# Another order of the work within one step of a fused scan

## The diff under test

Five operations move within the pass of the loop. On TensorE, `exponent(n+1)` goes from behind the second transposes of the gated y to in front of the first half of the spectral product; the first of these transposes go between the third and the fourth quarter of y; `turn_bc(n+2)` goes in front of the second spectral half. On ScalarE, `exp_e` goes in front of the first copy of the transposed y. On VectorE, the layer norm's statistics go from behind the residual, for chunk n-3, to behind the gating of the next pass, for chunk n-4. On GpSimd, `make_m(n+1)` and the small steps of the layer norm's root go to other places, and the four `low` parts run together.

```diff
@@ -2051,8 +2051,6 @@
                     h.dma_start(out=wm[:, :].rearrange("p (k d) -> p k d", k=8),
                                 in_=dr["m_hbm"].rearrange("(k p) d -> p k d", p=128)
                                 ).then_inc(*wm_in.inc)
-                if 0 <= n - 4 < NC:
-                    ln.root(h, n - 4)
                 if n == 1:
                     h.wait_ge(*small[6](0))
                     h.tensor_scalar_mul(hb[:, :], hb[:, :], 0.5).then_inc(*hbd.inc)
@@ -2068,30 +2066,27 @@
                     h.wait_ge(*x_in[k % NX](k // NX))
                     h.tensor_scalar(x_of(k), x_of(k), rs1[:, k:k + 1], None,
                                     op0=ALU.mult).then_inc(*x_sc.inc)
+                if n + 1 < NC:
+                    make_m(n + 1)
+                if 0 <= k < NC:
                     h.wait_ge(*x_sc(k))
                     h.tensor_tensor(x_of(k), x_of(k), bnl[:, :], op=ALU.add).then_inc(*x_pre.inc)
+                if 0 <= n - 4 < NC:
+                    ln.root(h, n - 4)
 
 
                 if n + 1 < NC:
+                    h.wait_ge(*m_done(n + 1))
                     if n > 0:
                         h.wait_ge(*root(n - 1, 1))
-                    else:
-                        h.wait_ge(*m_done(0))
-                    if n == 1:
-                        h.wait_ge(*hbd(0))
                     if n >= 4:
                         h.wait_ge(*ln.rooted(n - 4, 2))
                     if n >= 5:
                         h.wait_ge(*x_b(n - 5))
                     if n >= 3:
                         h.wait_ge(*x_pre(n - 3))
-                    low(n + 1, 0)
-                    low(n + 1, 1)
-                    h.wait_ge(*s_lo(n + 1, 1))
-                    make_m(n + 1)
-                    h.wait_ge(*m_done(n + 1))
-                    low(n + 1, 2)
-                    low(n + 1, 3)
+                    for q in range(4):
+                        low(n + 1, q)
                     h.wait_ge(*s_lo(n + 1, 3))
                 if n < NC:
                     q = ss[:, n:n + 1]
@@ -2262,13 +2257,16 @@
                 if xt:
                     turn_round(("xt", n - 5, 0))
                     ln.turn(h, n - 5, 2, 1)
+                if nxt:
+                    exponent(n + 1)
                 if f:
                     spectral(n - 6, 0)
                 if n < NC:
                     y(n, 2)
-                    y(n, 3)
                 if 0 <= n - 1 < NC:
                     turn_g(n - 1, 0)
+                if n < NC:
+                    y(n, 3)
                 if o:
                     out_proj(n - 2, 0)
                 if n < NC - 1:
@@ -2276,8 +2274,6 @@
                     update(n, 1)
                 if 0 <= n - 1 < NC:
                     turn_g(n - 1, 1)
-                if nxt:
-                    exponent(n + 1)
                 if o:
                     out_proj(n - 2, 1)
                 if n < NC - 1:
@@ -2285,10 +2281,10 @@
                     update(n, 3)
                 if nl:
                     turn_t(n - 3)
+                if n + 2 < NC:
+                    turn_bc(n + 2)
                 if f:
                     spectral(n - 6, 1)
-                if n + 2 < NC:
-                    turn_bc(n + 2)
                 if nl:
                     nonlin(n - 3, 0)
                     nonlin(n - 3, 1)
@@ -2384,6 +2380,8 @@
                     h.activation(out=xl[:, (k % 2) * 1024:(k % 2) * 1024 + 1024],
                                  in_=ps[2][:, :].bitcast(BF16),
                                  func=AF.Identity).then_inc(*ln.copied.inc)
+                if n + 1 < NC:
+                    exp_e(n + 1)
                 if 0 <= n - 1 < NC:
                     turned(n - 1, 0)
                 if n + 1 < NC:
@@ -2397,8 +2395,6 @@
                     soft(n - 2, 0)
                 if 0 <= n - 1 < NC:
                     turned(n - 1, 1)
-                if n + 1 < NC:
-                    exp_e(n + 1)
                 if n == 0:
                     folds(9, 10)
                 if n < NC:
@@ -2565,6 +2561,8 @@
                 if n < NC:
                     gated(n, 2)
                     gated(n, 3)
+                if 0 <= n - 4 < NC:
+                    ln.stats(h, n - 4)
                 if nxt:
                     make_bw(n + 1)
                 if n < NC - 1:
@@ -2586,7 +2584,6 @@
                 if nl:
                     residual(n - 3, 0)
                     residual(n - 3, 1)
-                    ln.stats(h, n - 3)
 
 
 def build_program():
```

## What the kernel has to compute

```python
def step(h, inp):                                  # the scan over tokens
    dA_t, x_t, dt_t, B_t, C_t = inp
    h = h * dA_t[:, :, None, None] + einsum('bh,bhp,bn->bhpn', dt_t, x_t, B_t)
    return h, einsum('bhpn,bn->bhp', h, C_t)
y = ys + D * xs
y = y * silu(z)                                    # gating
y = y * rsqrt(mean(y * y) + 1e-05) * norm_w
y = y @ W_out
t = y / sqrt(1.0 + y * y)
x = t @ W_nl + b_nl + x_normed + x                 # residual
x = x + 0.5 * (real(ifft(fft(layernorm(x)) @ w)) + bias)   # spectral product
```

## Where the time went without the edit

| quantity | value |
| --- | --- |
| time of before, median of 3 runs (lowest, highest) | 4756.15 us (4595.47, 4781.61) |
| the profiled execution's own time | 4600.18 us |
| span of its slowest core (all eight cores) | 4598.6 us (4573.5 to 4598.6) |
| busy over the whole span: TensorE, VectorE, ScalarE, GpSimd | 92%, 38%, 33%, 30% |
| busy from 4050 to 4250 us: TensorE | 178.54 us of 200 |
| the same: VectorE, ScalarE, GpSimd | 129.96, 113.48, 157.92 us |
| granted TensorE clock in that stretch | 1.00 |

### Profiler output for the unedited kernel

One profiled execution on the slowest core, in us unless ns is written; L12 is line 12 of the kernel. 1 busy time (PEld: TensorE's weight loads), 2 busy tenths in 40 slices (PEclk: granted clock), 3 DMA queues, 4 the chain that ended last, 5 costly groups with the idle time before them and its releaser, 6 DMA issues. The chain is left out here.

```text
span 4598.6 us, 69091 instructions; the slowest of 8 cores (4573.5 to 4598.6 us)
## 1 busy us (share of the span) xinstructions
PE 4236.6 (92%) x24076; PEld 2103.3 (46%) x24076; DVE 1762.0 (38%) x3210; ACT 1500.2 (33%) x2289; POOL 1385.4 (30%) x1307
## 2 busy tenths in 40 slices
PE   6999999989997999799999999899989967888888
PEld 2444444434443444344444444444456644444444
DVE  5411111016554454471111110344245545666664
ACT  3222222212321222222222221444334445555554
POOL 1111111115452332012111111433100027777785
PEclk8999999999998999899999999999999978999999
DMA  7611111173326532282111112733222153222221
GB/s 220 188 57 58 57 59 55 42 135 117 114 99 197 186 133 80 80 287 89 55 55 55 56 55 97 177 117 136 83 69 65 47 161 109 81 94 90 81 95 60
DMA packets 175517, 470.35 MB, mean 102 GB/s; under 512 B 34480, under 2 KB 59056, under 8 KB 174544
## 3 DMA queue, kind: packets, MB, share of 16 engines
q1 hardware_dynamic: 149056, 430.01, 27.9%
q0 software_dynamic: 26128, 35.93, 4.2%
HBM read 342.76 MB, written 140.18 MB: 105 GB/s over the span
## 5 line engine op out<-in xcount | busy, mean ns | idle before, releaser
L554 PE MATMUL p<-sb_f0a_xlt,sb_low 128*128 128x512 bf16 x2048 | 450.6, 382 | 20.0 <-DVE sb_low L654 11.4
L554 PE MATMUL p<-sb_f0b_xlt,sb_mamba_xlt 128*128 128x512 bf16 x2048 | 449.9, 381 | 16.0 <-DVE sb_f0b_xlt L625 8.5
L583 PE MATMUL p<-sb_f0a_w,sb_f0a_ht 128*128 128x512 bf16 x1792 | 390.8, 379 | 3.8 <-DVE sb_f0a_xr L687 3.8
L583 PE MATMUL p<-sb_f0b_w,sb_f0b_ht 128*128 128x512 bf16 x1792 | 390.8, 379 | 3.0 <-DVE sb_f0b_xr L687 3.0
L609 ACT ACTIVATE sb_f0a_ht<-p,sb_f0a_b 128x512 bf16<-128x512 f32 x256 | 175.9, 687 | 522.6 <-PE p L554 522.6
L609 ACT ACTIVATE sb_f0b_ht<-p,sb_f0b_b 128x512 bf16<-128x512 f32 x256 | 176.0, 687 | 514.8 <-PE p L554 514.8
L554 PEld LDWEIGHTS p<-sb_f0a_xlt,sb_low 128*128 128x128 bf16 x2048 | 200.4, 98 | 266.3 <-issue 31.6
L554 PEld LDWEIGHTS p<-sb_f0b_xlt,sb_mamba_xlt 128*128 128x128 bf16 x2048 | 200.4, 98 | 261.4 <-issue 25.7
L583 PEld LDWEIGHTS p<-sb_f0a_w,sb_f0a_ht 128*128 128x128 bf16 x1792 | 174.5, 98 | 211.6 <-issue 4.5
L583 PEld LDWEIGHTS p<-sb_f0b_w,sb_f0b_ht 128*128 128x128 bf16 x1792 | 174.4, 98 | 211.0 <-issue 3.7
L1125 PE MATMUL p<-sb_kt,sb_sm_q 128*128 128x512 bf16 (+3 forms) x1152 | 243.3, 369 | 19.3 <-DMA sb_sm_q<-q_hbm 19.3
(11 more groups left out here) (281 smaller groups left out, 6728.6 us busy)
## 6 DMA issues: line engine op xcount, KB each, us to landing
sb_sd_xs<-xs_hbm SPq DMA_DIRECT2D x32, 560.0 KB, 4.3
sb_f0a_ln_xin<-x SPq DMA_DIRECT2D x32, 512.0 KB, 6.1
sb_f0a_xr<-x SPq DMA_DIRECT2D x32, 512.0 KB, 5.8
xa_hbm<-sb_f0a_xr SPq DMA_DIRECT2D x32, 512.0 KB, 2.9
sb_qkv_ln_xin<-xa_hbm SPq DMA_DIRECT2D x32, 512.0 KB, 3.5
sb_sm_x<-xa_hbm SPq DMA_DIRECT2D x32, 512.0 KB, 5.6
xb_hbm<-sb_sm_x SPq DMA_DIRECT2D x32, 512.0 KB, 3.2
sb_sm_fold_w<-dft_w SPq DMA_DIRECT2D x32, 512.0 KB, 7.7
```

What stands on the lines that cost most here:

```text
L554: mm = h.matmul(ps[n % 4][:, :], self.w1[:, k * 4096 + ht * 128:k * 4096 + ht * 128 + 128], xl[:, k * 512:(k + 1) * 512], start=(k == 0), ...
L583: mm = h.matmul(ps[4 + half][:, :], self.ht[:, k * 512 + i * 128:k * 512 + i * 128 + 128], self.w2[:, k * 1024 + half * 512:k * 1024 + hal ...
```

## Expected

TensorE was taken to set the pace in the fused scan. Of 2.6 us of waits a step, 0.4 plus 0.6 us would stay as gain, 25 us in all: from 4600 to 4575 us, between 4540 and 4750 us.

## On the chip

New time over old: 1.015, so slower.

The changed kernel is slower: it took 1.015 times the time of the kernel before, with a 95% interval of 1.013 to 1.017. The profiled execution took 4656.74 us, against 4600.18 us for that of before. In some runs of every kernel here the cores of one half of the chip had a lower TensorE clock and a longer time; the medians over all six runs, 4662.28 us now and 4675.81 us before, hold such runs, while the ratios in this document leave them out (four runs of the changed kernel remain, 4656.74 to 4662.95 us). The span of the profiled execution is 4655.2 us, 56.6 us more than before.

What follows compares the result with a forecast made beforehand.

Steps and rivals of the forecast that it cites:

- TensorE's three waits: Fused scan, each step: 1.4 us before the first spectral half, 0.6 before the second, 0.6 before y's last quarter; reorder fills them.
- one new wait in front of the transposes of t: TensorE: transposes need ScalarE's copy, so come only 0.6 us earlier instead of 1.63; most room behind the exponent becomes a wait.
- about 1.0 us a pass, 25 us in all: Gain that stays: 0.4 us from the gap in y, 0.6 us from the second spectral wait and its neighbours.
- the delay of the state update on VectorE: Statistics, 1.29 us plus an aggregate, stand before the update, with 1.64 us idle there; it begins about 0.5 us later.
- A second term: TensorE's clock behind a wait: the prediction has no term for it and counts waits only by their length.
- The way to a slower kernel that was named: GpSimd's longer row of work delays the four residual parts; next y waits 2 us a step, 4650 us; slower by over 2%: 0.04.
- a time within 2%: Whole kernel: time within 2% of before, chance 0.93; faster by over 2% had 0.03, slower by over 2% 0.04.
- The width of that range: 4540 to 4750 us; upper end wide because one and the same kernel was timed between 4595 and 4782 us before.

## Review

### Why the prediction failed

The main cause of the loss: the new order on GpSimd put two additions of whole tiles (the mask's, then the residual's bias) beside a product of VectorE (B times the weights) that stands on the path to the state update, and that product took 3.88 us instead of 1.87 us. With the later of the two additions moved to where GpSimd stood idle, and nothing else, the kernel took 4570.22 us instead of 4656.74 us. The larger part of the loss is the product's length itself; the rest is TensorE's clock, which fell behind the long wait that the late product caused.

The account of one pass of the loop, from the runs: the new order on TensorE and ScalarE alone takes it from 24.55 to 23.28 us (-1.27). The rest of the change, with the bias's addition out of the product's way, takes it to 23.38 us (+0.10). With that addition back beside the product, but the clock kept up by filler work on TensorE, the pass takes 25.56 us (+2.18). Without the filler the clock falls and it takes 27.05 us (+1.49). Together that is +2.50 us. By the two passes of the changed kernel in which the clock stayed up without a filler (25.37 and 25.38 us) the split is 1.99 for the hold and 1.68 for the clock. Over 24 passes the growth is 54.6 us of the 56.6 us in the span.

Point by point:

- That TensorE's three waits would be filled was right: 37.2 us in front of the spectral product and 11.8 us in front of y, from 4050 to 4500 us, shrank to 3.3 us together.
- That most of the room would come back as one new wait in front of the transposes of t, behind ScalarE's state copies, was right in place. Its size, about 1 us (1.63 less 0.6), is near what the runs without the hold show: 1.17 us with the order on TensorE and ScalarE alone, 1.28 us with the bias's addition moved. In the changed kernel it was 3.44 us.
- That about 1.0 us a pass, 25 us in all, would stay was right for the order on TensorE, and a little small: 1.27 us a pass with that order alone.
- The step that failed is the delay of the state update on VectorE: "I estimate that update to begin about 0.5 us later against TensorE". It began 2.28 us later (2.77 us behind its products instead of 0.49). The estimate put the statistics' 1.5 us in front of a product of unchanged length. But the statistics hardly mattered: with them in front and the bias's addition out of the way the update began 0.60 us behind its products, 0.1 us later than before; with the statistics alone put back behind the residual it stayed at 2.76 us and the wait at 3.44 us, with the product at 5.42 us. What counted was the neighbour on GpSimd, whose change of order the prediction looked at for GpSimd's own delays only.
- A second term was put at nothing: a wait was taken to cost its length. Behind 3.44 us of idle time TensorE's granted clock fell from full to about half (1.00 to 0.55; its two levels are 2.4 and 1.2 GHz), and in that pass the second half of the spectral product took 3.35 us instead of 1.89. In 22 of 24 such passes it took over 2.6 us; with the wait filled with 48 products whose result is never read it took 1.90 us in every pass, and the kernel was 44.6 us faster for doing more.
- The way to a slower kernel that was named, GpSimd delaying the rests of the state and so the next y, did not happen: y waited 3.3 us in 450 us. GpSimd did the harm, but through VectorE.
- The forecast of a time within 2% held (4656.74 us, 1.5% slower, and inside 4540 to 4750 us); the direction, 4575 us and so faster, did not. The width of that range came from the spread of the timings and not from a way to lose, so that it held the time is luck.

On the hold: in the changed kernel each half of the product ended 0.54 to 0.55 us behind the GpSimd addition that was running when it began. The Trainium skill, "SBUF — State Buffer", section "SBUF: two separate sides", says that VectorE and GpSimd share one pair of SBUF ports, that an instruction of VectorE with two SBUF inputs contends for it with one of GpSimd that reads SBUF, and that who comes first keeps it for the whole instruction. The trace agrees with it for GpSimd's additions. For the scaling of a tile by a column it agrees only in part. In the kernel before, the scaling ran from 4206.32 to 4209.18 us and the product, with two SBUF inputs, from 4206.70 to 4208.57 us, inside it. Its first half took 1.27 us and ended 1.65 us behind the start of the scaling; its second half took 0.68 us while the scaling still ran. With the order on TensorE and ScalarE alone the product began 0.59 us behind the scaling instead of 0.38, and its first half, now 1.06 us long, again ended 1.65 us behind the scaling's start. So the scaling held the product at first, but not to its own end; the measurement decides.

On the clock: the granted clock was 1.00 over the idle time in front of the transposes and 0.55 over the spectral half behind it. The Trainium skill, "TensorE: Matmul & The Clock Gate", Part 1, says that the clock has two levels, 1.2 and 2.4 GHz, and that the lower one comes with idleness. The trace agrees in 22 of 24 passes.

### What to carry to other kernels

When operations move on one engine, list what runs beside them on VectorE and GpSimd before and after: in this kernel a VectorE product of two SBUF tiles on the path lost 2 us a pass beside GpSimd's additions of two tiles, and moving one addition of 2.35 us into GpSimd's idle time was worth 86.5 us. One long gap on TensorE is not the same as several short ones: three waits of 0.6 to 1.4 us a pass cost no clock, nor did one of 1.17 to 1.28 us, but one of 3.44 us did in 22 of 24 passes. And when two instructions end within 0.01 us of each other, as a VectorE and a ScalarE one did in front of the transposes here, the profile can name the wrong one as releaser; the program's waits say which it was.

### What was not expected of the hardware

The hold works both ways, and by kind of operation. GpSimd's addition of the bias took 2.80 us beside the product and 2.35 us alone; its addition to the normed tile took 3.39 us before, where it began beside another VectorE product of two SBUF inputs (1.22 us), and 2.35 us in the changed kernel, where none ran. Its scaling by a column took 2.86 or 2.87 us, with the product beside it and without. It let the product through in the middle: the product's first half ended 1.65 us behind the start of the scaling, wherever it had begun, and the second half ran freely. Why an addition holds the product to its end and a scaling does not is left open.

The clock did not fall in every pass: in 2 of 24 the same wait left the second spectral half at 1.90 us, and the pass took 1.7 us less. What decides that is left open; no run here was made for it.
